# The product with C of every second eight states moves from VectorE to GpSimd in a Mamba layer

**Profiler page.** The page is one execution under the profiler, slowest core; times in us unless marked ns, Lnnn a source line. Parts: engine busy times, 40 slices in busy tenths (PEclk is TensorE's granted clock), DMA queues, the critical chain, the costliest instruction groups (busy, mean ns, idle before and its releaser), DMA issues.

```text
span 3082.0 us, 46617 instructions; the slowest of 8 cores (3033.1 to 3082.0 us)
## 1 busy us (share of the span) xinstructions
PE 2309.1 (75%) x14080; PEld 1313.9 (43%) x14080; DVE 2245.2 (73%) x1791; ACT 1977.4 (64%) x3482; POOL 537.8 (17%) x534
## 2 busy tenths in 40 slices
PE   3444442698686899598899687799788788588858
PEld 2322221455353545353455353455443444344535
DVE  4377775899995989996978995897997765870030
ACT  3266664698694977695877694695776594680221
POOL 1112221232221312030211031231121020110000
PEclk8768775899798999798999799999889899689979
DMA  8688987755256454156555245555335435136636
GB/s 167 156 147 144 154 138 127 165 180 176 63 176 204 134 157 148 47 148 201 156 159 160 66 122 168 166 154 162 107 96 137 150 115 150 60 103 191 198 124 215
DMA packets 226361, 446.19 MB, mean 145 GB/s; under 512 B 26940, under 2 KB 51836, under 8 KB 224888
## 3 DMA queue, kind: packets, MB, share of 16 engines
q1 hardware_dynamic: 224056, 406.90, 44.5%
q0 software_dynamic: 2064, 36.31, 9.6%
HBM read 462.93 MB, written 52.43 MB: 167 GB/s over the span
## 4 chain that ended last, share of the span: by engine, by line
PE 37%; ACT 16%; DMA 15%; DVE 12%; issue 11%; SPq 5%; DVEq 4%; ACTq 1%; POOL 0%; POOLq 0%
PE psPP L859 12%; ACT dA L1033 5%; DVE hall L1198 4%; PE psPP L831 4%; PE psPP L880 4%; DMA wxi<-s_Wi 3%; SPq L590 3%; PE psY L781 3%; DMA pw<-s_W 3%; PE psPP L799 3%; PE psF L730 3%; ACT L1033 2%; ACT L1086 2%; DMA diag<-s_diag 2%; ACT hT L1086 2%
## 5 line engine op out<-in xcount | busy, mean ns | idle before, releaser
L1198 DVE TENSOR_TENSOR_SCAN hall<-dA,hall 128x1544 bf16<-128x1544 f32 (+1 forms) x384 | 1148.6, 3009 | 61.5 <-ACT dA L1033 55.1
L1033 ACT ACTIVATE dA<-delta,vec_sb 128x384 f32<-128x384 f32 (+1 forms) x1536 | 754.2, 568 | 112.7 <-DVE hall L1198 62.7
L831 PE MATMUL psPP<-xnT,pw 128*128 128x384 bf16 (+1 forms) x3072 | 509.9, 311 | 40.8 <-ACT hT L1086 26.1
L859 PE MATMUL psPP<-pw,hT 128*128 128x512 bf16 x2048 | 468.0, 386 | 58.3 <-DMA pw<-s_W 57.8
L681 POOL COPY hall<-carry 128x8 bf16<-128x8 bf16 x192 | 221.4, 1155 | 1126.1 <-PE psY L781 1121.3
L831 PEld LDWEIGHTS psPP<-xnT,pw 128*128 128x128 bf16 x3072 | 299.6, 99 | 199.3 <-issue 56.7
L1187 DVE TENSOR_TENSOR hall<-dxb,bcB 128x3072 bf16<-128x3072 bf16 (+1 forms) x192 | 300.8, 1569 | 92.6 <-PE psY L781 60.3
L781 PE MATMUL psY<-hall,eye 128*128 128x384 bf16 (+1 forms) x1536 | 284.7, 333 | 100.7 <-DVE hall L1208 95.4
L1208 DVE TENSOR_TENSOR hall<-hall,bcC 128x3072 bf16<-128x3072 bf16 (+1 forms) x192 | 302.1, 1574 | 42.0 <-POOL carry L687 25.0
L859 PEld LDWEIGHTS psPP<-pw,hT 128*128 128x128 bf16 x2048 | 199.1, 99 | 309.9 <-issue 91.7
L687 POOL COPY carry<-hall 128x8 bf16<-128x8 bf16 x192 | 204.6, 1066 | 717.9 <-DVE hall L1198 707.6
(11 more groups left out here) (127 smaller groups left out, 2625.1 us busy)
## 6 DMA issues: line engine op xcount, KB each, us to landing
pw<-s_W SPq DMA_DIRECT2D x768, 256.0 KB, 3.0
diag<-s_diag SPq DMA_DIRECT2D x80, 480.0 KB, 3.7
wxi<-s_Wi SPq DMA_DIRECT2D x96, 256.0 KB, 3.1
wz<-s_Wz SPq DMA_DIRECT2D x96, 256.0 KB, 3.1
pw<-s_Wo SPq DMA_DIRECT2D x96, 256.0 KB, 4.4
pw<-s_Wqk SPq DMA_DIRECT2D x96, 256.0 KB, 3.0
pw<-s_Wv SPq DMA_DIRECT2D x48, 256.0 KB, 3.0
xq<-x SPq DMA_DIRECT2D x17, 512.0 KB, 4.6
```

Of the source, the lines that this page charges most:

```text
L831: mm = e.matmul(out=psP[c % 4][:, 0:t], lhsT=pw[:, w % NPW, k * 128:(k + 1) * 128], rhs=xnT[:, k, 0:t], start=(k == 0), stop=False)
L859: mm = e.matmul(out=psP[(1 + at) % 4][:, :], lhsT=hT[:, 2 * kp + kk, j * 128:(j + 1) * 128], rhs=pw[:, w % NPW, kk * 512:(kk + 1) * 512], ...
L1033: o = e.activation(out=seg[:, n, 2:2 + t], in_=delta[:, g % 2, 0:t], func=AF.Exp, scale=col(V_A, 16 * (g % 16) + 4 * (grp % 4) + n))
L1198: e.tensor_tensor_scan(out=seg, data0=dA[:, grp % 3, 0:4 * (t + 2)], data1=seg, initial=0.0, op0=ALU.mult, op1=ALU.add).then_inc(sc_dve, 1)
```

**Timings so far.**

| what | value |
|---|---|
| time, median of 3 runs | 3081.75 us (3072.21 to 3284.03) |
| time of the profiled execution | 3083.56 us |
| its span, slowest core | 3082.0 us |
| spans of the eight cores | 3033.1 to 3082.0 us |
| busy, share of the span | PE 75%, DVE 73%, ACT 64%, POOL 17% |
| chain of waits, share by engine | PE 37%, ACT 16%, DMA 15%, DVE 12%, issue 11% |

**Reference program.**

```python
delta = softplus(einsum('blr,er->ble', dt_low, W_dt) + b_dt)
A = -exp(A_log)
def step(h, inp):
    d_t, B_t, C_t, x_t = inp
    dA = exp(d_t[..., None] * A)
    dBx = d_t[..., None] * B_t[:, None, :] * x_t[..., None]
    h = h * dA + dBx
    y = sum(h * C_t[:, None, :], axis=-1)      # over the 16 states
    return h, y
y = y + xc * D_param
y = y * silu(z)
out = einsum('ble,de->bld', y, W_out) + b_out
```

**Patch.** The product with C is made by POOL (the new step gall_p) for the second eight states of each unit, and by DVE as before for the first eight. The new step has a semaphore of its own, g_pl; y waits for g_mul or g_pl, and the load of the next chunk's C waits for both. The scheduler gets the step on POOL with a duration of t * 0.0115 + 0.1 us, t being the chunk's tokens.

```diff
@@ -144,7 +144,11 @@
             for r in range(2):
                 add("DVE", t * 0.00865 + 0.08, due + r * hs / 2, "scan", 2 * h + r, after=[("exps", 2 * h + r), ("dbx", h), ("carry_ld", h)])
             add("POOL", 0.5, due + hs / 2, "carry_st", h, after=[("scan", 2 * h + 1)])
-            add("DVE", t * 0.00449 + 0.05, due + 1.4 * hs, "gall", h, after=[("carry_st", h), ("c_load", p)])
+            if b == 0:
+                add("DVE", t * 0.00449 + 0.05, due + 1.4 * hs, "gall", h, after=[("carry_st", h), ("c_load", p)])
+            else:
+                add("POOL", t * 0.0115 + 0.1, due + 1.4 * hs, "gall_p", h, after=[("carry_st", h), ("c_load", p)])
+                at[("gall", h)] = at[("gall_p", h)]
             add("PE", 8 * tile_us(t), due + 1.4 * hs, "y", h, after=[("gall", h), ("gate_b", g - 1)])
             if b == 1:
                 if p + 1 == NCH or g % 16 >= PAIRED:
@@ -407,7 +411,7 @@
 
     wz_ld = sems("wz_ld", 2); dt_mm = sem("dt_mm"); sp_act = sem("sp_act"); dl_add = sem("dl_add"); dx_mul = sem("dx_mul")
     bx_mul = sem("bx_mul"); da_exp = sem("da_exp"); ca_ld = sem("ca_ld"); sc_dve = sem("sc_dve"); ca_st = sem("ca_st")
-    g_mul = sem("g_mul"); y_mm = sem("y_mm"); z_mm = sem("z_mm"); z_ev = sem("z_ev"); yd_add = sem("yd_add")
+    g_mul = sem("g_mul"); g_pl = sem("g_pl"); y_mm = sem("y_mm"); z_mm = sem("z_mm"); z_ev = sem("z_ev"); yd_add = sem("yd_add")
     yf_mul = sem("yf_mul")
 
     pw_ld = sems("pw_ld", NPW); pw_mm = sem("pw_mm"); xq_ld = sems("xq_ld", 3); xl_act = sem("xl_act")
@@ -585,7 +589,11 @@
                 e.wait_ge(row_st, 16 * (p + 1))
                 dst, done, r0 = (bcB, bb_ld, 0) if name == "b_load" else (bcC, bc_ld, 16)
                 if p >= 1:
-                    e.wait_ge(bx_mul if name == "b_load" else g_mul, 32 * p)
+                    if name == "b_load":
+                        e.wait_ge(bx_mul, 32 * p)
+                    else:
+                        e.wait_ge(g_mul, 16 * p)
+                        e.wait_ge(g_pl, 16 * p)
                 for n in range(16):
                     e.dma_start(out=dst[:, n, 0:TOK[p]],
                                 in_=s_rows[p, r0 + n:r0 + n + 1, 0:TOK[p]].broadcast_to((128, TOK[p]))).then_inc(done, 16)
@@ -685,6 +693,16 @@
                 e.wait_ge(sc_dve, 2 * h + 2)
                 e.wait_ge(ca_ld, h + 1)
                 e.tensor_copy(out=carry[:, c, 8 * b:8 * b + 8].rearrange("p (n o) -> p n o", o=1), in_=segs(hall[:, h % 3, :], 8, t)[:, :, t + 1:t + 2]).then_inc(ca_st, 1)
+            elif name == "gall_p":
+                h, = a
+                b, p, t = h % 2, h // 32, TOK[h // 32]
+                e.wait_ge(sc_dve, 2 * h + 2)
+                e.wait_ge(ca_st, h + 1)
+                if h % 32 == 1:
+                    e.wait_ge(bc_ld, 256 * (p + 1))
+                seg = segs(hall[:, h % 3, :], 8, t)[:, :, 2:2 + t]
+                e.tensor_mul(out=seg, in0=seg,
+                             in1=bcC[:, 8 * b:8 * b + 8, 0:t]).then_inc(g_pl, 1)
 
     def tensor_program(e):
         dts = zs = 0
@@ -774,7 +792,7 @@
             elif name == "y":
                 h, = a
                 g, b, t = h // 2, h % 2, TOK[h // 32]
-                e.wait_ge(g_mul, h + 1)
+                e.wait_ge(g_mul if b == 0 else g_pl, g + 1)
                 if b == 0 and g >= 1:
                     e.wait_ge(yf_mul, g)
                 for n in range(8):
```

**Effect.** The kernel now needs 5.7% more time.

The changed kernel is slower by 5.7%: the ratio of its time to that of the kernel before is 1.057, 95% interval 1.0527 to 1.0613. (Ratios here leave out executions in which the cores of one die ran at a lower clock; the medians, 3256.0 us against 3084.7 us, contain one of them on either side.) The profiled execution took 3235.29 us, its span is 3233.8 us, 151.8 us longer than the span before.

What follows compares the result with a forecast made beforehand. No engine was taken as full; DVE was the serial path of a unit. A 234 us loss on DVE, less perhaps a quarter for idle time, plus some for later steps, gave +180 on 3082: 3260 us, range 3090 to 3450.

Steps and rivals of the forecast that it cites:

- The step that decided: Where scans run beside matmuls: POOL's copies wait for DVE's two-input instructions, so DVE would wait for POOL's 4.5 us product.
- The price of a product on POOL: Product with C on POOL: 4.5 us per unit of 384 tokens, 3.04 us per short one, from the scheduler's model.
- The loss on DVE: DVE loses 4.5 us to win 1.75: +2.75 us in 64 units, +1.8 us in 32 short ones, 234 us together.
- DVE's idle share: DVE idle 15% where scans run beside matmuls; it was to take up perhaps a quarter of the 234 us.
- the later y and the carry copies queued behind the product: Behind POOL's product: both come later and give back some of what idle time takes up; no separate size given.
- The strongest way to the other side: Product does not hold DVE up; about 150 us relieved, PE passes two thirds, about 2980 us; faster by over 2%: 0.10.

**Why the prediction was right.**

The main cause of the loss is shown: POOL's product and DVE's instructions with two SBUF inputs do not run side by side, and the time that POOL needs for the product is mostly lost on DVE. With the product replaced by fills that keep POOL as long but read nothing, the changed kernel went from 5.7% slower than the kernel before to 1.9% (3235 to 3134 us in the profiled executions), and in the old order of steps from 5.1% to 0.8%. The trace says the same: DVE's busy time rose by 180 us although 151 us of work had left it, and a scan that met a product lasted 8.69 instead of 3.37 us.

The runs divide the 5.7 points of the ratio (1 point is about 31 us) as follows, taken in this order and each to about half a point. The new order of steps with the product still on DVE costs 1.35. DVE's relief from the product, with PE's sum over the states (y) released at once, takes off 1.8. A step of 5.4 us on POOL that reads nothing, so that y comes later, costs 2.3. The reading, and with it the hold-up, costs the last 3.8, about 117 us. What part of this came through longer matmuls was not separated: in the changed kernel PE was busy for 2348.4 us instead of 2309.1, at a mean granted clock of 0.864 of full speed instead of 0.878.

Point by point:

- The step that decided was that DVE would have to wait for POOL's long product, as POOL's small copies wait for DVE's scans; it was concluded from one copy on POOL that ended just with a scan. It held, in both directions: DVE's scans of 384 tokens went from 3.37 to 3.75 us in the mean of the middle of the program, and POOL's product is 5.52 us when undisturbed and 7.11 us there.
- The price of a product on POOL, taken from the scheduler's own step as 4.5 us for 384 tokens, was too low. It is 5.52 us, and for 256 tokens 3.75 instead of 3.04 us. (The estimate of 6.7 us from the Trainium skill, page "GPSIMD Engine Reference", "Elementwise", was for float32 and too high for this bf16 product.) That the same model was right for DVE's scans and products said nothing for POOL.
- The loss on DVE, +234 us by the sum: with the right price, had all of it been lost, it would have been 473 - 151 = +322 us. It was +180, because 30% of POOL's product time fell into DVE's gaps or beside instructions that don't conflict. The sum had put every microsecond on DVE and then let idle time take up a quarter of the total. The price was too low and the overlap too small, and the two errors in part cancelled.
- DVE's idle share (16% in the stretch used, which the prediction rounded to 15%) was to take up a quarter of the 234 us, and the later y and the carry copies queued behind the product were to add a few us again. The later y was sized far too low: it and POOL's occupied queue cost 2.3 points, about 71 us, and a loss from the new order of steps, 1.35 points or 42 us, was no term of the sum at all. The hold-up less the relief, which the sum put at some 176 us after DVE's idle share, came to about 63 us (117 - 54) in the time. With fills instead of the product the kernel was 0.8% (old order) to 1.9% (new order) slower than before, although DVE was busy for 133 to 137 us less.
- So the mechanism and the direction were right, and the size was luck: the forecast of 3260 us against about 3258 (1.057 of 3082) is closer than its terms deserve.
- The strongest way to the other side, about 2980 us if DVE were relieved and two thirds of 150 us came through, was not reached even free of charge: with the product left out and y released at once, the kernel was 0.4% faster (3060 us). DVE was busy for 143 us less there and idle for 120 us more, for the most part waiting for PE and ScalarE. Against the same order of steps with the product on DVE, the relief was worth 54 of 151 us, about a third of itself.

**What to carry to other kernels.**

Before work is moved from VectorE to an idle GpSimd, look for small GpSimd instructions in the trace that end together with a VectorE instruction: here a copy of 0.2 us lasted 3 us beside a scan, and the long instruction then held the scan up in turn, so the move cost most of 5.5 us to win 1.75. The hold-up appears as longer instructions and not as idle time, so compare mean lengths by line, two-input lines against one-input lines. Price the best case first by leaving the work out: here it was worth 0.4%. And price the slower producer apart, by a step that is as long but reads nothing: here the later result cost 2.3 points of the 5.7.

**What the runs showed of the hardware.**

- GpSimd multiplies two bf16 operands of 128 x 3072 elements in 5.52 us and of 128 x 2048 in 3.75 us; VectorE needs 1.75 and 1.22 us. GpSimd fills 128 x 3072 in 2.66 us.
- Fills on GpSimd leave VectorE's two-input instructions at their lengths: with 192 of them, the scans of 384 tokens took 3364 ns (3365 before).
- The scaling of a row of 1024 float32 elements to bf16 on VectorE (a tensor_scalar with one operand in SBUF) is held up too: 803 ns in the mean of the kernel before, 1124 ns with the products on GpSimd, and 942 ns with the fills, which read nothing. The statistics over 512 elements and the additions out of PSUM stayed within 3 ns of what they were before in the changed kernel.
- In the one timeline shown, GpSimd came next: its product, which had begun (1392.33 us) during VectorE's product with B, ran before the scan that VectorE began at 1393.78 us.
